# A recommender tower on one core: blocks of two tiles, unrolled, with nine tables looked up by one-hot matmuls

### What does this kernel compute?

```python
# 26 tables of 128 columns: nine have 1,000 rows, the others 1,250, 12,500 or 125,000
e = jnp.stack([tbl_0[ids[:, 0]], ..., tbl_25[ids[:, 25]]], axis=1)     # (2048, 26, 128) f32
combined = jnp.concatenate([e, r_dense_x[:, None, :]], axis=1)         # (2048, 27, 128)
interact = jnp.einsum('bfd,bgd->bfg', combined, combined)
z = interact[:, _TRIU_I, _TRIU_J]                                      # 351 pairs
h = jnp.concatenate([z, r_dense_x], axis=1)                            # 479 columns
h = jnp.maximum(h @ W_top1 + b_top1, 0.0)                              # 512
h = jnp.maximum(h @ W_top2 + b_top2, 0.0)                              # 256
y = h @ W_top3                                                         # (2048, 1)
```

### What was edited?

Nine tables are looked up by one-hot matmuls instead of six, and 17 are gathered instead of 20. A look-up covers a block of two tiles (256 columns) instead of a quarter (512). There are no loops left: the look-ups, the transposes of the next tile and pieces of an MLP are put in the four gaps behind a tile's groups of products, by a table worked out at build time. One-hot blocks have 12 buffers instead of 3, gathered rows 3 instead of 4, and are given free by units of up to eight tables. All ids are loaded at the start by two transfers. The last two tiles have an MLP each, of 128 columns. The scratch for the descriptors of dynamic transfers is set to 4,096 bytes.

```diff
-QUARTERS = 4
-TILES = 4
-QCOLS = TILES * P
+TILES = BATCH // P
+LAST = TILES - 1
...
-ONE_HOT = [0, 1, 4, 8, 9, 13]
+ONE_HOT = [0, 1, 4, 8, 9, 13, 17, 21, 23]
...
-OH_BUFS = 3 if NO % 3 == 0 else 4
+OH_BUFS = 12
+ACT_CHUNKS = [3, 7]
+BLOCK = 2 * P
+LOOKUPS = (TILES // 2) * NO
+HEAD_LOOKUPS = NO + 1 + NO % 8
+GAPS = 4
+ROW_BUFS = 3
+BATCHES = [(t, 2) for t in range(0, TILES - 2, 2)] + [(TILES - 2, 1), (TILES - 1, 1)]
...
+def lookups_until(n):
+    return min(LOOKUPS, HEAD_LOOKUPS + n * NO // (2 * GAPS))
+def gap_lookups(t, g):
+    return range(lookups_until(GAPS * t + g), lookups_until(GAPS * t + g + 1))
+def gap_pieces(t, g):
+    if t == LAST - 1:
+        return {0: [(NB - 4, 6)], 1: [(NB - 3, 0)], 2: [(NB - 3, 1), (NB - 3, 2)], 3: [(NB - 3, 3), (NB - 3, 4)]}[g]
+    pieces = []
+    for b in range(NB - 3):
+        for at, j in (((2, 2), 0), ((2, 3), 1), ((3, 0), 2), ((3, 1), 3), ((3, 2), 4), ((3, 3), 5), ((4, 0), 6)):
+            if (t, g) == (2 * b + at[0], at[1]):
+                pieces.append((b, j))
+    return pieces
...
+            # gpsimd
             for t in range(TILES):
-                pool.wait_ge(idx_loaded[t], 16)
-                gather(t)
-            with pool.Fori(1, QUARTERS) as q:
-                for t in range(TILES):
-                    pool.wait_ge(ring_filled, rows_read(q - 1, t))
-                    pool.wait_ge(idx_loaded[t], 16 * (q + 1))
-                    settle(pool)
-                    gather(t)
+                if t < 2:
+                    pool.wait_ge(idx_loaded[t], 16)
+                for u, (first, n) in enumerate(T_UNITS):
+                    if t >= ROW_BUFS:
+                        pool.wait_ge(ring_filled, UNIT_NO["T", t - ROW_BUFS, u] + 1)
+                    for i in range(first, first + n):
+                        f = GATHERED[i]
+                        pool.indirect_dma_start(
+                            rows[:, t % ROW_BUFS, i, :], None, tables[f],
+                            bass.IndirectOffsetOnAxis(ap=idx[:, t, f:f + 1], axis=0)).then_inc(
+                                gathered[t % ROW_BUFS][u], 16)
...
+            # tensor
+            def look_up(q):
+                k = q % NO
+                if q >= NO and q % 2:
+                    spread((q + 1) // 2)
+                for c in range(CHUNKS):
+                    if by_act(q, c):
+                        pe.wait_ge(one_hot_made_act, act_made_count(q, c))
+                    else:
+                        pe.wait_ge(one_hot_made, dve_made_count(q, c))
...
+                    if c == 0 and q >= 2:
+                        pe.wait_ge(table_read, q - 1 if q < NO else q)
+                    hot = one_hot[:, (q * CHUNKS + c) % OH_BUFS, :]
+                    pe.matmul(table_bank(q), tab_hi[0:CROWS, k, c, :], hot, start=(c == 0), stop=False)
+                    pe.matmul(table_bank(q), tab_lo[0:CROWS, k, c, :], hot, start=False,
+                              stop=(c == CHUNKS - 1)).then_inc(one_hot_used, 1)
...
+            for t in range(TILES):
+                for g in range(GAPS):
+                    products(t, g)
+                    if g == 3 and t < LAST - 1:
+                        transposes(t + 1, 1)
+                        transposes(t + 1, 2)
+                    for q in gap_lookups(t, g):
+                        look_up(q)
+                    if g == 1 and t < LAST:
+                        transposes(t + 1, 0)
+                    fill(t, g)
...
+            for b in (NB - 2, NB - 1):
+                for j in range(PIECES):
+                    mlp_piece(b, j)
...
+            # vector
+            for t in range(TILES):
+                for g in range(GAPS):
+                    read_products(t, g)
+                    if g == GAPS - 1 and t < LAST:
+                        read_transposed(t + 1)
+                    for q in [*gap_lookups(t, g)[1:], *gap_lookups(t, g + 1)[:1]]:
+                        compare_table(q)
...
-    nc = bacc.Bacc("TRN2", target_bir_lowering=False, num_devices=1)
+    nc = bacc.Bacc("TRN2", target_bir_lowering=False, num_devices=1, dynamic_dma_scratch_size=4096)
```

More of the change, by code:

```diff
@@ L69, with batch_of, act_reads, dve_reads @@
 PCHUNKS = NF // IROWS
[L70 to L96, removed]
+N1, N2 = HID1 // P, HID2 // P
+PIECES = N1 + N2 + 1
+ACCS = 2
+DENSE_BUFS = 3
+def batch_of(t):
+    return t // 2 if t < LAST else NB - 1
+def lookups_until(n):
[11 more added lines that the diff above has]
+    return pieces
+UNITS = [("T", 0, u) for u in range(NT)]
+for _t in range(TILES):
+    UNITS += [("G", _t, 0), ("G", _t, 1)]
+    if _t < LAST:
+        UNITS += [("T", _t + 1, 0)]
+    UNITS += [("G", _t, 2), ("G", _t, 3)]
+    if _t < LAST:
+        UNITS += [("T", _t + 1, 1), ("T", _t + 1, 2)]
+UNIT_NO = {u: n for n, u in enumerate(UNITS)}
+def act_reads(n):
+    kind, _, u = UNITS[n]
+    return kind == "G" or u != DVE_UNIT
+def dve_reads(n):
+    kind, _, u = UNITS[n]
+    return kind == "G" or u == DVE_UNIT
+def act_read_count(n):
+    return sum(act_reads(m) for m in range(n + 1))
+def dve_read_count(n):
+    return sum(dve_reads(m) for m in range(n + 1))
+def by_act(q, c):
+    return q < NO and c in ACT_CHUNKS
+def act_made_count(q, c):
+    return sum(by_act(a, d) for a in range(min(q, NO)) for d in range(CHUNKS)) + sum(
+        by_act(q, d) for d in range(c + 1))
+def dve_made_count(q, c):
+    return CHUNKS * q + c + 1 - act_made_count(q, c)
 def pair_rows():
@@ L122, in dlrm @@
         tab_lo = sb("tab_lo", [P, NO, CHUNKS, DIM], F32R)
-        looked_up = sb("looked_up", [P, 2, NO, QCOLS])
-        rows = sb("rows", [P, TILES, NG, DIM])
+        looked_up = sb("looked_up", [P, 2, NO, BLOCK])
+        rows = sb("rows", [P, ROW_BUFS, NG, DIM])
         ct = sb("ct", [P, 2, GROUPS, SBLK, FPAD])
         z = sb("z", [P, 2, NF, HALF_G])
[L127 to L130, removed]
+        pairs = sb("pairs", [PCHUNK, 2, PCHUNKS, BLOCK])
+        dense_t = sb("dense_t", [P, DENSE_BUFS, BLOCK])
+        h1 = sb("h1", [P, N1, BLOCK])
+        h2 = sb("h2", [P, N2, BLOCK])
         w1_sb = sb("w1_sb", [P, PCHUNKS + 1, HID1])
[L132 to L136, removed]
+        w2_sb = sb("w2_sb", [P, N1, HID2])
+        w3_sb = sb("w3_sb", [P, N2])
+        b1_sb = sb("b1_sb", [P, N1])
+        b2_sb = sb("b2_sb", [P, N2])
+        one_hot = sb("one_hot", [CROWS, OH_BUFS, BLOCK], F32R)
         small = sb("small", [33, BATCH // 2])
         ids16 = small[0:NO, :].bitcast(F16)
-        y = small[32:33, 0:HALF]
+        y = small[32:33, 0:BLOCK]
         one = sb("one", [P, 1])
         minus_row = sb("minus_row", [P, CHUNKS])
-        distance = sb("distance", [CROWS, QCOLS])
+        distance = sb("distance", [CROWS, BLOCK])
         pick = sb("pick", [NO, NO, CROWS], F16)
@@ L237, in z_view, with z_free @@
         def z_view(t, gu, s):
-            at = (t % 2) * GROUPS + gu * G_PER_UNIT
-            return z[32 * s:32 * s + NF, t // 2, :, at:at + G_PER_UNIT].rearrange(
-                "p f (b g) -> p b g f", b=2)
+            b = batch_of(t)
+            at = (t - BATCHES[b][0]) * GROUPS + gu * G_PER_UNIT
+            return z[32 * s:32 * s + NF, b % 2, :, at:at + G_PER_UNIT].rearrange("p f (b g) -> p b g f", b=2)
+        def z_free(eng, t, gu):
+            b = batch_of(t)
+            if gu == 0 and t == BATCHES[b][0] and b >= 2:
+                eng.wait_ge(z_stored[b % 2], 16 * SBLK * (b // 2))
@@ new lines, in ids_bank, with table_bank, acc, dense_view @@
+        def ids_bank(q):
+            return ring[1][:, 0, :].rearrange("p (r n) -> p r n", r=2) if q in (2, 3) else spread_ids[:]
+        def table_bank(q):
+            return (mlp[0] if q < NO and q % 2 else table_out)[:, 0, :]
+        def acc(b, j):
+            return mlp[(PIECES * b + j) % ACCS][:, 0, 0:BATCHES[b][1] * P]
+        def dense_view(b):
+            t, n = BATCHES[b]
+            return dense_t[:, t // 2 % DENSE_BUFS, t % 2 * P:(t % 2 + n) * P].rearrange(
+                "p (t s g) -> p s t g", t=n, s=SBLK)
@@ L243, in _, with regroup @@
         @block.sync
         def _(sp):
[L245 to L251, removed]
+            def regroup(b):
+                t, n = BATCHES[b]
+                last = UNIT_NO["G", t + n - 1, G_UNITS - 1]
                 for s in range(SBLK):
                     if s == 0:
-                        sp.wait_ge(ring_read_act, by_act)
-                        settle(sp)
+                        sp.wait_ge(ring_read_act, act_read_count(last))
@@ L270, in regroup @@
[L270 to L283, removed]
+                        sp.wait_ge(ring_read_dve, dve_read_count(last))
+                    sp.dma_start(z_dram[b][:, :, s, :], z[32 * s:32 * s + NF, b % 2, 0:ZCOLS, 0:n * GROUPS]).then_inc(
+                        z_stored[b % 2], 16)
+                if b >= 2:
+                    sp.wait_ge(mlp_filled, PIECES * (b - 2) + N1)
@@ new lines, in regroup @@
+                sp.wait_ge(z_stored[b % 2], 16 * SBLK * (b // 2 + 1))
+                cols = n * P
```

(285 more changed lines are left out.)

320 lines of the change are left out of this document (63 added, 257 removed).

### What did one profiled run look like?

The page is one execution under the profiler, slowest core; times in us unless marked ns, Lnnn a source line. Parts: engine busy times, 40 slices in busy tenths (PEclk is TensorE's granted clock), DMA queues, the critical chain, the costliest instruction groups (busy, mean ns, idle before and its releaser), DMA issues.

```text
span 760.0 us, 6708 instructions
## 1 busy us (share of the span) xinstructions
PE 441.6 (58%) x2174; PEld 352.7 (46%) x2174; DVE 233.8 (31%) x333; ACT 204.7 (27%) x385; POOL 307.2 (40%) x329
## 2 busy tenths in 40 slices
PE   2521228707274936728191874818465592899797
PEld 1310015606153736627171753717343472788695
DVE  2401115302243725011061663203052471532420
ACT  3201015503211303313140211414140130454632
POOL 7777740365454170634527054361707236000000
PEclk9999999956575977959696695968878595899989
DMA  5731110011131011311121011310112001100210
GB/s 157 194 93 52 52 31 1 22 48 33 41 93 31 8 52 28 81 31 28 42 73 54 0 39 31 78 48 8 55 38 75 21 21 48 38 20 1 58 39 19
DMA packets 41220, 35.75 MB, mean 47 GB/s; under 512 B 31401, under 2 KB 34721, under 8 KB 41070
## 3 DMA queue, kind: packets, MB, share of 16 engines
q0 software_dynamic: 10240, 20.99, 9.7%
q1 hardware_dynamic: 28948, 14.37, 7.4%
q10 hardware_dynamic: 2016, 0.19, 0.2%
HBM read 29.77 MB, written 5.76 MB: 47 GB/s over the span
## 4 chain that ended last, share of the span: by engine, by line
another core or an unknown queue 45%; PE 36%; issue 7%; ACT 5%; DVE 4%; DMA 2%; SPq 1%; DVEq 0%; ACTq 0%
PE ring L440 14%; PE mlp L381 4%; PE table_out L381 3%; ACT ct L536 3%; PE mlp L382 3%; DVE one_hot L653 3%; PE table_out L382 3%; PE ring L410 3%; PE mlp L466 2%; PE mlp L475 1%; DMA z<-in_tbl 1%; DVE z L669 1%; PE mlp L468 1%; PE mlp L365 1%
## 5 line engine op out<-in xcount | busy, mean ns | idle before, releaser
L328 POOL DMA_INDIRECT rows<-in_tbl,idx x320 | 304.9, 953 | 335.8 <-DMA idx<-in_ids 241.9
L440 PE MATMUL ring<-ct 128*128 128x108 f32 x1024 | 163.5, 317 | 73.1 <-DVE z L669 67.1
L440 PEld LDWEIGHTS ring<-ct 128*128 128x128 f32 x1024 | 164.1, 234 | 89.6 <-DVE z L669 68.8
L579 ACT COPY z<-ring 27x216 f32<-27x216 f32 x64 | 33.3, 521 | 337.4 <-remote 218.0
L668 DVE COPY z<-ring 27x216 f32<-27x216 f32 x64 | 33.7, 527 | 271.7 <-remote 180.4
L381 PE MATMUL mlp<-one_hot,tab_hi 125*128 125x512 f32 x96 | 55.1, 573 | 98.7 <-DVE one_hot L653 71.9
L653 DVE TENSOR_SCALAR one_hot<-spread_ids,row_no 125x512 fp32r<-125x512 f32 x108 | 77.5, 747 | 112.3 <-remote 72.5
L381 PE MATMUL table_out<-one_hot,tab_hi 125*128 125x512 f32 x96 | 56.7, 590 | 60.8 <-issue 27.3
L410 PE MATMUL ring<-ident,rows 128*128 128x128 f32 x320 | 47.8, 297 | 55.5 <-DVE z L669 29.7
L381 PEld LDWEIGHTS mlp<-one_hot,tab_hi 125*128 125x128 f32 x96 | 22.0, 229 | 117.3 <-DVE one_hot L653 81.7
L653 DVE TENSOR_SCALAR one_hot<-mlp,row_no 125x512 fp32r<-125x512 f32 x72 | 51.0, 748 | 81.9 <-remote 66.2
(11 more groups left out here) (40 smaller groups left out, 249.8 us busy)
## 6 DMA issues: line engine op xcount, KB each, us to landing
z_dram<-z SPq DMA_DIRECT2D x32, 175.5 KB
rows<-in_tbl,idx POOLq DMA_INDIRECT x320
z<-in_tbl SPq DMA_DIRECT2D x6, 500.0 KB
pairs<-z_dram SPq DMA_DIRECT2D x16, 117.0 KB
dense_t<-in_dense_cols SPq DMA_DIRECT2D x1, 1024.0 KB
pairs<-z_dram SPq DMA_DIRECT2D x8, 104.0 KB
w_sb<-in_W_top SPq DMA_DIRECT2D x1, 702.0 KB
w_sb<-in_W_top SPq DMA_DIRECT2D x1, 512.0 KB
```

The costliest lines, as they stand in the source:

```text
L328: pool.indirect_dma_start(rows[:, t, s, :], None, tables[f], bass.IndirectOffsetOnAxis(ap=idx[:, t, f:f + 1], axis=0)).then_inc(gathered[t ...
L440: mm = pe.matmul(ring[r][:, i // 4, (i % 4) * n:(i % 4 + 1) * n], left, right, start=True, stop=True)
L579: act.copy(z_view(t, gu, 0), gram_view((UNITS * t + u) % 2, 0))
```

### How long did it take before?

| what | value |
|---|---|
| timed, median of 3 | 449.35 us |
| the profiled execution | span 760.0 us |
| TensorE busy in it | 441.6 us, 2174 matmuls |
| VectorE, ScalarE, GpSimd busy | 233.8, 204.7, 307.2 us |
| granted TensorE clock, mean | 0.811 |
| gathers | 320, from 3.1 to 642.6 us |

### What was predicted before the run?

Gathers on GpSimd bound the kernel before (403 + 42 = 445 us); after, TensorE would: 350 us behind a head of 50 to 55, plus some 12, about 415 us, range 388 to 445.

### Faster or slower?

The kernel now needs 7.1% more time.

The kernel after the change takes 481.05 us (median of 4 runs, 479.94 to 484.2) against 449.48 us of the kernel before on the same chip: 1.0712 times, with a 95% interval of 1.0668 to 1.0756. It is 31.6 us slower.

A forecast was written before the change was run, and what follows sets the result against it.

The forecast's parts named there:

- the gathers bounded the kernel before: GpSimd's queue before the change: 320 gathers, one every 1.25 us, take 400 us and end near 403.
- a tail of 42 us: End of the kernel before: from the reading of the last transposed features to the end, added to 403 for 445.
- the profile's 760 us: Profiled execution before: 760 us, with long waits of all engines while GpSimd gathers, taken to belong to that execution.
- 60 us of gathers: GpSimd after the change: 48 gathers fewer save 60 us, so it ends near 343.
- the floor is about 380: Whole kernel after the change: with GpSimd ending near 343 and a shorter last batch, the floor is about 380 us.
- TensorE's sum: TensorE behind the head: look-ups 110, products 117, MLP 92 and transposes about 30 make 350 us.
- a head of 50 to 55: Start of the new kernel: estimated at 50 to 55 us, with nine tables instead of six, of half the columns.
- 12 us for the end: End of the new kernel: some 12 us of store, reload and last layers.
- 61 look-ups of 256 columns: TensorE behind the head: 61 of 72 look-ups, 488 pairs of matmuls at about 0.225 us, take 110 us.
- VectorE would follow close behind: VectorE after the change: compares at an estimated 0.43 us are 210 us, with copies about 305, close behind TensorE.
- The strongest way to the other side: TensorE and VectorE wait for one another in each gap, or the clock falls: 50 us more, 465 us; slower had 0.15.

### Why was the prediction wrong?

The forecast was 415 us, 34 us faster; measured were 481 us against 449.5, slower by 7.1% (6.7 to 7.6%).

**The main cause.** TensorE is the limit after the change, and the look-ups of the three added tables filled it. In a steady stretch of four tiles it was busy for 100.14 of 104.91 us. With the three tables gathered again instead of looked up, and the rest of the new build kept, the kernel took 442.6 us, 38 us less, and TensorE was busy for 375.2 us instead of 425.7. With the product with the low part of the tables left out and half of the compares with it, it took 419.3 us, 62 us less, while leaving out half of the compares alone gave 8 us.

**That the gathers bounded the kernel before: right.** By the forecast's count 320 gathers, one every 1.25 us, end at 403, and with a tail of 42 us that makes 445. Leaving out 36 of them, 45 us, brought 449 to 421.3 us. The new build with six tables gathers without a break from 3.1 to 404.4 us.

**That the profile's 760 us belonged to the profiled execution: right.** Fourteen other executions of the kernel before, taken beside the experiments, had spans of 446 to 450 us. The nearly same program with 36 gathers fewer had a profiled span of 420.0 us and none of those waits. What made that one execution long was not tried.

**That 60 us of gathers go, so that GpSimd ends near 343 and the floor is about 380: right for the gathers, and worth nothing.** After the change GpSimd starts its last gather at 377.9 us, after 36 us of waiting for TensorE. With the low part and half of the compares left out it starts it at 344.9. Putting 48 gathers back beside the new look-ups gave 483.0 us against 481: the freed time was all on an engine that no longer set the end. No run came near 380; the shortest took 419.3 us.

**That TensorE's sum would be 350 us behind a head of 50 to 55, with 12 us for the end: this step failed.** The head is what stands ahead of the products of the first tile. The span of 478.4 us is a head of 68.0, 381.4 us in which TensorE is busy behind it, and 29.0 us in which it is idle there (16.7 up to 418.6 us and 12.2 behind it). The forecast's terms make 414.5. The windows (start and end, us, busy time of TensorE, its weight loads, VectorE, ScalarE and GpSimd; granted clock, share of DMA, GB/s):

```profile
56.00:63.00 7.00, 6.81 (x28) 5.41 (x28) 5.72 (x15) 3.41 (x10) 5.38 (x6) 0.51 0.27 70
...
68.00:418.60 350.60, 333.86 (x2471) 309.80 (x2469) 278.84 (x610) 162.50 (x381) 209.83 (x223) 0.99 0.25 63
418.60:478.40 59.80, 47.56 (x314) 41.72 (x314) 12.34 (x18) 21.98 (x52) 0.00 (x0) 0.91 0.18 37
```

The parts, forecast and measured. The first five are TensorE's busy time behind the head, counted in the trace from each matmul's start to the next one's start, or to its own end where TensorE then stood idle:

| part | forecast, us | measured, us |
|---|---|---|
| 61 look-ups of 256 columns | 110 | 127 |
| spreads of the ids | not in the sum | 11 |
| MLP | 92 | 96 |
| products | 117 | 116 |
| transposes | 30 | 31 |
| idle behind the head | 12 | 29 |
| head | 50 to 55 | 68 |

What was too low:

- A pair of look-up matmuls of 256 columns takes 0.26 us on average, not 0.225: 17 us in all. In one undisturbed look-up it is 0.249 (1.99 us for eight pairs). The forecast halved a pair of 512 columns.
- The spreads, small matmuls that copy a table's ids onto 125 partitions for the compares, were not in the sum: 30 pairs, 11 us.
- The head ends 13 to 18 us later than forecast. From 56 to 63 us TensorE runs at a granted clock of 0.51, the lower of its two levels, 1.2 GHz, and look-up matmuls there start 0.21 us apart instead of 0.12. But this is not what made the head long: with the product with the low part left out, half of the look-up matmuls, the first products start at 68.0 us too. In the chain that ended last, loads of the nine tables take 40 of the first 53 us; with six tables to load and fewer look-ups ahead of the products the head ends at 58.5. The forecast had given 50 to 55 without a row for it.
- Behind the head TensorE was idle for 29 us, not 12. Nearly all of it is in these waits (window 68 to 478.4; us in total, times, longest):

```profile
PE mlp L469 <- DMA pairs<-z_dram: 9.9, 2, 5.1
PE spread_ids L384 <- DVE one_hot L669: 9.7, 5, 2.7
PE ring L438 <- DVE z L688: 5.5, 14, 0.5
PE table_out L416 <- DVE one_hot L669: 1.7, 3, 0.6
```

The loads in the chain of the head (start, us, what; `z` holds the tables as they arrive):

```profile
2.33 12.65 DMA z<-in_tbl
...
17.39 13.04 DMA z<-in_tbl
...
38.05 14.59 DMA z<-in_tbl
```

In round numbers the look-ups gave 17 us of the 64 by which the span exceeds the forecast's terms, the idle time 17, the head 15, the spreads 11 and the MLP 4.

A page of the Trainium skill, "TensorE: Matmul & The Clock Gate", section "Back-to-back issue gap", gives N / 2.4 + 2.5 ns for a single matmul of N columns at the full clock, by estimate 109 ns for 256, and says that in a stream of weight loads and matmuls both set the spacing. The trace shows 120 ns for matmuls that each load their own weights, 11 ns above the first figure; the second statement would allow for that, but no run here tells what the difference is due to, and the measured figure is the one that counts here.

**That VectorE would follow close behind: right.** Its compares take 0.40 us each, where 0.43 was estimated. With TensorE relieved of the low part alone the kernel stopped at 453.2 us, and only with half of the compares gone as well did it reach 419.3. So the new build has a second limit 28 us below the first.

**The strongest way to the other side was named with a price of 50 us, and its mechanism was there at a third of that.** It said that TensorE and VectorE would wait for one another in each gap, or the clock would fall in part of the stretches. Behind the head TensorE waits 16.9 us for VectorE (9.7 + 5.5 + 1.7), relieving VectorE of half of the compares gives 8 us in all, and the clock between 68.0 and 418.6 us was 0.99. The outcome it named, 465 us, was nearer than the forecast, but most of the way there was work that the sum had too low or left out.

The rebuild without the added tables is a small gain: 442.6 against 449.1 us, with 34 us from the end of its last gather to the end of the program; which part of the rebuild gives the 6.5 us was not tried.

### What carries over to other kernels?

When work moves from the engine that sets the end to one that is next, price the whole of the receiving engine from first to last instruction, head, idle time and small helpers too: here a sum 66 us too low made 34 us of gain out of 31.6 us of loss. A run that only relieves the first limit shows how far the second is: in the old build 36 gathers fewer gave 28 of 45 us and left TensorE busy for 89.43 of 94.31 us of a stretch, before it was charged with any added look-up. Take half of a matmul's time for half of its columns only where a row of that size shows it.

### What did the runs show of the hardware that was not expected?

- Look-up matmuls of 256 columns start 0.12 us apart at a granted clock of 1.00 (229.93 to 231.92 us), so two of them take 0.24 us where the half of a pair of 512 was put at 0.225.
- After 5.1 us without work TensorE's next six matmuls took 2.93 us at a granted clock of 0.50 (431.7 to 434.6), while six of the same kind took 1.31 us at 1.00 (from 437.01): each exposed trip by DRAM costs its wait and a slow start.
- Gathers took 0.94 us and started 1.25 us apart with 17 or 20 tables, in loops or unrolled, and with the scratch set to 4,096 bytes as without: GpSimd's pace was the same in all of these builds.
